# One fused kernel (depthwise convolution, shifted-window attention, MLP): an earlier centring of strip 1, an earlier bias table, fewer fillers

## The chip, the cores and the metric

The kernel runs on the 8 cores of one Trainium2 chip. Each core works on 4 of 32 images, and the cores exchange nothing. The metric is the device time of the slowest core in microseconds (us); three runs of the kernel before gave a median of 513.84 us (513.61 to 514.02). All times below are microseconds unless marked ns.

## The reference

The input x has shape (32, 56, 56, 128). What is computed, cut to what matters:

```python
x = depthwise_conv3x3(x, kernel with centre tap 0) + x          # 8 taps, plus x itself
y = layernorm(x) * norm1_w + norm1_b
win = windows(roll(y, -3))                                      # 7x7 windows: 49 tokens each
q, k, v = split_heads(win @ qkv_w.T)                            # 8 heads of 16
attn = softmax(q @ k.T * scale + bias[rel_index] + mask)        # bias from a small MLP over offsets
x = x + unwindow(attn @ v) @ proj_w.T + proj_b
z = layernorm(x) * norm2_w + norm2_b
out = x + gelu(z @ fc1_w.T + fc1_b) @ fc2_w.T + fc2_b
```

## The kernel before

**Tiling.** A core's 4 images are cut into 32 strips of 7 rows: 8 windows of 49 tokens, 392 tokens, with the 128 channels on the partitions. Every strip goes through the same stages: eight taps (`tap_0` to `tap_7`, VectorE) that end in x0; layernorm 1 (`centre_1` and `variance_1` on TensorE, `square_1`, `log_1` and `root_1` on ScalarE, `normalise_1` on VectorE, giving y); the products q, k and v on TensorE, their copies to SBUF on ScalarE and, for half of v, VectorE; `scores` on TensorE; `add_table` on VectorE, which adds the bias table to the scores out of PSUM; the softmax shared by VectorE (maxima, sums, inverses), POOL (subtract, multiply) and ScalarE (exponential); transposes, `prob_by_v`, `projection`, then layernorm 2 and the MLP. For q and k, y is split into a rounded high part (`high_1`, ScalarE) and the remainder (`low_1`, POOL), and three matmuls are summed.

**Order.** It is written out by hand. Each engine runs its own function `step(t)` for t from 0 on, and a step is a fixed list of operations, each on the strip that its offset gives: `on(tap_5, t - 2)` is tap 5 of strip t - 2. Engines work strictly in order and meet through semaphores. A number behind a name, as in `tap_5(2)`, is the strip, counted from 0.

On VectorE, step 3 ends with taps 0 to 4 of strip 2, and step 4 has `tap_5(2)`, `normalise_1(1)`, `tap_6(2)`, `add_table(0)`, `tap_7(2)`, `maxima_0(0)` and so on. Taps are in place: each waits for the one before.

**The table.** `inner_table` adds the relative bias (`bias_q`, which comes through a round trip to HBM and is copied to partitions 64 and up by L300) and the window mask (`wmask`) in four VectorE adds (L263). It is called once, in front of the first `add_table`. A second table for the bottom strips is made by POOL, one add after each of four of its steps.

**Fillers.** `warm(n)` issues n matmuls (two rows each in the trace, as 32-bit matmuls run in two passes) into a PSUM bank that nobody reads. They stand before `centre_1` of strips 1 and 2, `product_v` of strips 0 and 1, and the first `scores`.

**Waits around the change.** `product_v(n)` waits for y of strip n; `product_q(n)` for its high and low part and for `add_table(n - 1)`, whose PSUM banks it reuses; `centre_1(n)` for the last tap of strip n; `scores(n)` for the second copy of k. `normalise_1(n)` waits for rstd of strip n (`root_1`, L442).

Of the kernel before, what the change touches and what calls it, by code (L numbers as in the profile page):

```python
# [52 lines left out]
def build(nc, x, columns, pairs, qkv_centre, win_mask, late, rel_rows, out):  # L53
    with ExitStack() as ctx:
# [82 lines left out]
        def bank(name):  # L137
            return ps_all[:, BANK[name], :]

        def ps(name):  # L140
            return ps_all[:, BANK[name], 0:TOK]
# [90 lines left out]
        def on(operation, n):  # L232

            if 0 <= n < STRIPS:
                operation(n)

        STEPS = STRIPS + 74
# [8 lines left out]
        def strip_x0(n):  # L246
            return x0[:, n % X0S, :]
# [13 lines left out]
        def add_mask(eng, last, p):  # L261

            return eng.tensor_tensor(  # L263
                table[:, last, :, p * 2 * N:(p + 1) * 2 * N].rearrange("q g (e k) -> q g e k", e=2),
                bias_q[:, ::-1, :].rearrange("q k (g e) -> q g e k", e=2),
                wmask[:, last, p, :].unsqueeze(1).unsqueeze(1).broadcast_to([C, GROUPS, 2, N]), ALU.add)
# [123 lines left out]
        def _(act):  # L390
# [55 lines left out]
                act.activation(y_r[:, 0, :], y[:], ACT.Copy).then_inc(y_hi, 1)  # L446

            def copy_q(n):
                act.wait_ge(q_mm, n + 1)
                act.activation(q[:, n % 2, 0:TOK], ps("product_q"), ACT.Identity, scale=SCALE, bias=b_q[:])\  # L450
                   .then_inc(q_ready, 1)
# [89 lines left out]
            def step(t):  # L541
                on(log_1, t - 3)
                on(copy_k_odd, t - 4)
                on(root_1, t - 3)
                on(high_2, t - 6)
                on(copy_prob_t_0, t - 5)
                on(gelu_set, t - 6)
                on(copy_prob_t_1, t - 5)
                on(gelu_2, t - 6)
                on(high_1, t - 3)  # L550
                on(gelu_0, t - 6)
                on(gelu_1, t - 6)
                on(gelu_3, t - 6)
                on(attention, t - 5)
                on(log_exp_set, t - 5)
                on(copy_v_even, t - 3)
                on(exponentials_0, t - 4)
                on(copy_q, t - 3)
                on(square_2, t - 5)
                on(exponentials_1, t - 4)  # L560
                on(copy_k_even, t - 3)
                on(square_1, t - 2)
                on(log_2, t - 5)
                on(root_2, t - 5)

            for t in range(STEPS):
                step(t)

        @block.vector
        def _(dve):  # L570
# [60 lines left out]
            def inner_table():  # L631

                dve.wait_ge(mask_in, 16)
                dve.wait_ge(bias_up, 16)
                for p in range(PAIRS):
                    ins = add_mask(dve, 0, p)
                ins.then_inc(table_ready, 1)
# [28 lines left out]
            def all_scores():  # L666
                return ps_s[:, :, 0:TOK]
# [45 lines left out]

            def add_table(n):
                if n == 0:
                    inner_table()
                    dve.wait_ge(table_ready, 1)
                dve.wait_ge(s_mm, n + 1)
                if n == PER - 1:
                    dve.wait_ge(edge_table_ready, PAIRS)  # L720
                dve.tensor_tensor(soft[:, n % SOFTS, :, :], all_scores(),  # L721
                                  table[:, int(n % PER == PER - 1), :, :], ALU.add).then_inc(biased, 1)
# [50 lines left out]
            def step(t):  # L773
                on(normalise_2, t - 6)
                on(inverses_1, t - 5)
                on(tap_5, t - 2)
                on(residual_2, t - 7)
                on(normalise_1, t - 3)
                on(tap_6, t - 2)
                on(add_table, t - 4)  # L780
                on(tap_7, t - 2)
                on(maxima_0, t - 4)
                on(tap_0, t - 1)
                on(maxima_1, t - 4)
                on(tap_1, t - 1)
                on(residual_1, t - 5)
                on(copy_v_odd, t - 3)
                on(sums_0, t - 4)
                on(tap_2, t - 1)
                on(tap_3, t - 1)  # L790
                on(inverses_0, t - 4)
                on(tap_4, t - 1)
                on(sums_1, t - 4)

            offset_features()
            dve.wait_ge(columns_in, 16)
            for t in range(STEPS):
                step(t)

        @block.tensor  # L800
        def _(pe):


            def warm(times):
                for _ in range(times):
                    pe.matmul(ps_all[:, IDLE_BANK, 0:C], mean_w[:], mean_w[:], start=True, stop=True)
# [53 lines left out]
                return ins  # L860

            def centre_1(n):
                if 0 < n < 3:
                    warm(6)
                pe.wait_ge(conv_done, n + 1)
                pe.matmul(ps("centre_1"), centre, strip_x0(n), start=True, stop=True).then_inc(xc1_mm, 1)  # L866
# [17 lines left out]

            def product_v(n):
                if n < 2:
                    warm(8)
                pe.wait_ge(y_ready, n + 1)
                for w in range(PER):
                    for h in range(2):  # L890
                        ins = pe.matmul(bank("product_v")[64 * h:64 * h + N, w * 64:(w + 1) * 64], y[:, w * N:(w + 1) * N],  # L891
                                        wv[:, h, :], start=True, stop=True)
                ins.then_inc(v_mm, 1)

            def scores(n):
                if n == 0:
                    warm(4)
                pe.wait_ge(k_odd_ready, n + 1)
                after(pe, z_ready, n - 1)
                for p in range(PAIRS):  # L900
                    ins = scores_of_pair(n, p)
                ins.then_inc(s_mm, 1)
                if n == 0:
                    late_bias_products()
# [99 lines left out]
            def step(t):  # L1004
                on(transposes_3, t - 3)
                on(fc1_2, t - 4)
                on(fc1_0, t - 4)
                on(fc1_1, t - 4)
                on(fc1_3, t - 4)
                on(prob_by_v, t - 3)  # L1010
                on(product_v, t - 1)
                on(projection, t - 3)
                on(product_q, t - 1)
                on(product_k, t - 1)
                on(centre_2, t - 3)
                on(centre_1, t)
                on(fc2_0, t - 4)
                on(variance_2, t - 3)
                on(fc2_1, t - 4)
                on(variance_1, t)  # L1020
                on(fc2_2, t - 4)
                on(fc2_3, t - 4)
                on(transposes_0, t - 2)
                on(transposes_1, t - 2)
                on(scores, t - 1)
                on(transposes_2, t - 2)

            for t in range(STEPS):
                step(t)
# [63 lines left out]
```

## Time and profile before

| what | value |
|---|---|
| median of three runs | 513.84 us |
| profiled execution | 513.9 us, span of its slowest core (core 3) 512.1 us |
| spans of the eight cores | 510.1 to 512.1 us |
| busy share of the span | PE 95%, DVE 90%, ACT 89%, POOL 61% |
| chain that ended last | PE 76%, DVE 15%, issue 3%, POOL 3% |
| granted clock, mean per core | 0.983 to 0.987 |

PE is TensorE's matmuls, DVE is VectorE, ACT is ScalarE, POOL is GpSimd, SP issues the DMAs. The profiled execution's own time is 1.8 us longer than its span. The spans count from a core's first to its last instruction. The granted clock is the share of full speed (2.4 GHz) that TensorE got; 0.5 is 1.2 GHz. Over most of the span the engines stand at nine tenths or more; the first tenth of it, up to some 60 us, is where VectorE, ScalarE and TensorE still wait for each other in turn, and there the change lies.

### The profile page before, as it was taken

To read this page: it belongs to the slowest core of one execution; us is meant where nothing else is said; L and a number is where in the kernel's file an instruction comes from. 1 tells how busy PE (TensorE), PEld (TensorE's weight loads), DVE (VectorE), ACT (ScalarE), POOL (GpSimd) and SP (SyncE) were. 2 spreads that over 40 slices of the span, in tenths; PEclk is the share of its full clock that TensorE was granted. 3 is DMA by queue.
4 is the path that set the end of the run, shared out by engine and by line. 5 is a ranking of instruction groups with operands and counts; after the bars stand their busy time and mean duration, and the time that the engine had idled before them with its cause. 6 is when DMAs were issued, how large, how long until landed. Compare 5 with 4: busy or idle time off the path is not lost.

```text
span 512.1 us, 15883 instructions; the slowest of 8 cores (510.1 to 512.1 us)
## 1 busy us (share of the span) xinstructions
PE 488.2 (95%) x6916; PEld 364.0 (71%) x6916; DVE 462.8 (90%) x679; ACT 456.7 (89%) x750; POOL 312.6 (61%) x208
## 2 busy tenths in 40 slices
PE   7875899999999999999999999999999999999886
PEld 6763577777777777777777777777777777777653
DVE  6878999999999999999999999999999999986621
ACT  3325899999999999999999999999999999999974
POOL 4117777777666766677666766677666766665530
PEclk9697999999999999999999999999999999999999
DMA  7331122222112222222112222222112220000000
GB/s 186 95 127 62 62 75 79 79 77 78 49 48 79 79 77 76 79 79 77 50 46 78 79 81 73 79 77 79 53 43 78 79 85 7 19 19 18 18 17 31
DMA packets 18692, 34.21 MB, mean 67 GB/s; under 512 B 1803, under 2 KB 16830, under 8 KB 18622
## 3 DMA queue, kind: packets, MB, share of 16 engines
q1 hardware_dynamic: 18622, 33.19, 19.6%
q8 instruction: 55, 0.90, 0.7%
q14 instruction: 15, 0.12, 0.1%
HBM read 26.68 MB, written 6.43 MB: 65 GB/s over the span
## 4 chain that ended last, share of the span: by engine, by line
PE 76%; DVE 15%; issue 3%; POOL 3%; DMA 1%; ACT 1%; POOLq 0%; SPq 0%; ACTq 0%; DVEq 0%
PE ps_all L858 10%; PE ps_all L891 5%; PE ps_all L848 5%; PE ps_all L943 4%; PE ps_all L937 4%; DVE acc L657 4%; PE ps_all L870 4%; PE ps_all L866 4%; PE ps_all L991 4%; PE ps_all L947 3%; PE ps_all L951 3%; PE ps_all L1002 3%; PE ps_all L995 3%; PE ps_all L998 3%; DVE soft L721 2%
## 5 line engine op out<-in xcount | busy, mean ns | idle before, releaser
L657 DVE SCALAR_TENSOR_TENSOR acc<-x_in,columns_sb,acc 128x392 f32<-128x392 f32 (+1 forms) x192 | 134.6, 701 | 1.6
L360 POOL TENSOR_TENSOR prob<-soft,inv_den 128x784 f32<-128x784 f32 x32 | 56.7, 1770 | 75.0 <-DVE inv_den L742 75.0
L344 POOL TENSOR_TENSOR y_r<-y,y_r 128x392 fp32r<-128x392 f32 x32 | 34.0, 1062 | 76.8 <-ACT y_r L446 76.8
L858 PE MATMUL ps_all<-late_sb,prob 128*128 128x128 f32 x512 | 69.1, 279 | 2.4 <-POOL prob L360 1.1
L858 PEld LDWEIGHTS ps_all<-late_sb,prob 128*128 128x128 f32 x512 | 57.7, 142 | 19.2 <-issue 6.6
L365 POOL TENSOR_TENSOR prob<-soft,inv_den 128x784 f32<-128x784 f32 x32 | 55.4, 1731 | 13.8 <-DVE inv_den L752 13.8
L348 POOL TENSOR_TENSOR soft<-soft,neg_max 128x784 f32<-128x784 f32 x32 | 58.0, 1811 | 7.6 <-DVE neg_max L726 7.6
L721 DVE TENSOR_TENSOR soft<-ps_all,table 128x1568 f32<-128x1568 f32 x32 | 57.2, 1789 | 4.4 <-PE ps_all L848 2.3
L353 POOL TENSOR_TENSOR soft<-soft,neg_max 128x784 f32<-128x784 f32 x32 | 57.9, 1808 | 0.0
L370 POOL TENSOR_TENSOR z_r<-z,z_r 128x392 fp32r<-128x392 f32 x32 | 42.1, 1317 | 10.7 <-ACT z_r L509 10.7
L539 ACT ACT_TABLE_LOAD x32 | 41.1, 1283 | 0.6
L536 ACT ACT_TABLE_LOAD x32 | 41.1, 1283 | 0.6
L654 DVE SCALAR_TENSOR_TENSOR acc<-x_in,columns_sb 128x392 f32<-128x392 f32 (+1 forms) x32 | 37.4, 1170 | 0.7 <-DMA x_in<-in_x 0.7
L891 PE MATMUL ps_all<-wv,y 128*49 128x64 f32 x1024 | 35.3, 221 | 0.0
L870 PE MATMUL ps_all<-sq,mean_w 128*128 128x392 f32 x64 | 28.2, 524 | 6.3 <-ACT sq L434 6.3
L848 PE MATMUL ps_all<-k,q 32*49 32x98 f32 (+1 forms) x2048 | 33.6, 255 | 0.4 <-ACT k L459 0.4
L481 ACT ACTIVATE prob_t<-ps_all 128x784 f32<-128x784 f32 x32 | 26.4, 825 | 7.0 <-PE ps_all L858 7.0
L737 DVE TENSOR_REDUCE den<-soft 128x16 f32<-128x784 f32 x32 | 31.0, 970 | 1.5 <-ACT soft L471 0.6
L891 PEld LDWEIGHTS ps_all<-wv,y 128*49 128x49 f32 x1024 | 30.6, 124 | 2.4 <-issue 0.2
L759 DVE SCALAR_TENSOR_TENSOR x<-ps_all,b_proj,x 128x392 f32<-128x392 f32 x32 | 20.0, 624 | 13.5 <-PE ps_all L943 13.4
L747 DVE TENSOR_REDUCE den<-soft 128x16 f32<-128x784 f32 x32 | 30.8, 963 | 1.2 <-ACT soft L477 1.2
L937 PEld LDWEIGHTS ps_all<-prob_t,v 128*32 128x32 f32 x2048 | 25.1, 110 | 9.2 <-issue 8.0
(147 smaller groups left out, 1335.7 us busy)
## 6 DMA issues: line engine op xcount, KB each, us to landing
x_in<-in_x SPq DMA_DIRECT2D x28, 756.0 KB, 5.4
out_y<-y_out SPq DMA_DIRECT2D x32, 196.0 KB, 1.9
x_in<-in_x SPq DMA_DIRECT2D x4, 924.0 KB, 6.3
late_sb<-in_late SPq DMA_DIRECT2D x1, 640.0 KB, 5.8
qkv_centre_sb<-in_qkv_centre SPq DMA_DIRECT2D x1, 256.0 KB, 7.3
wmask<-in_win_mask SPq DMA_DIRECT2D x1, 196.0 KB, 11.1
bias_q<-rel_rows SPq DMA_DIRECT2D x7, 10.7 KB
bias_q<-bias_q SPq DMA_DIRECT2D x1, 75.0 KB
```

The costliest lines, as they stand in the source:

```text
L348: pool.tensor_tensor(half_of_soft(n, 0), half_of_soft(n, 0), per_row(neg_max, 0), ALU.add)\
L353: pool.tensor_tensor(half_of_soft(n, 1), half_of_soft(n, 1), per_row(neg_max, 1), ALU.add)\
L360: pool.tensor_tensor(prob[:, n % 2, 0 * ROWS_H:1 * ROWS_H, 0:N], half_of_soft(n, 0), per_row(inv_den, 0), ALU.mult).then_inc(prob_ready[0], 1)
L365: pool.tensor_tensor(prob[:, n % 2, 1 * ROWS_H:2 * ROWS_H, 0:N], half_of_soft(n, 1), per_row(inv_den, 1), ALU.mult).then_inc(prob_ready[1], 1)
L370: pool.tensor_tensor(z_r[:, 1, :], z[:], z_r[:, 0, :].bitcast(F32), ALU.subtract).then_inc(z_lo, 1)
L657: return dve.scalar_tensor_tensor(out=sums, in0=src(dy, dx), scalar=scale, in1=sums, op0=ALU.mult, op1=ALU.add)
L721: dve.tensor_tensor(soft[:, n % SOFTS, :, :], all_scores(), table[:, int(n % PER == PER - 1), :, :], ALU.add).then_inc(biased, 1)
L848: ins = pe.matmul(ps_s[64 * e:64 * e + queries, g, p * 2 * N:(p + 1) * 2 * N], q[at, n % 2, w * N:w * N + queries], k[at, n % 2, w, :, :]. ...
L858: ins = pe.transpose(to[:, p * 128:(p + 1) * 128], prob[:, n % 2, m:m + 2, :].rearrange("q e k -> q (e k)"), ident)
L870: pe.matmul(ps("variance_1"), mean_w[:], sq1[:], start=True, stop=True).then_inc(var1_mm, 1)
L891: ins = pe.matmul(bank("product_v")[64 * h:64 * h + N, w * 64:(w + 1) * 64], y[:, w * N:(w + 1) * N], wv[:, h, :], start=True, stop=True)
L937: ins = pe.matmul(bank("prob_by_v")[32 * g:32 * g + 32, w * N:(w + 1) * N], v[:, n % VS, w, 32 * g:32 * g + 32], prob_t[:, g, w // 2, w % ...
```

## The change

Three edits, all in the order of the first strips; every strip is computed with the same operations.

- `centre_1(1)` is taken out of its place behind `product_k(0)` and put behind `product_v(0)`; `square_1(1)` is put before `copy_q(0)` on ScalarE.
- `inner_table()` is called between `tap_4(2)` and `tap_5(2)` and no longer inside `add_table(0)`. VectorE's steps 3 and 4 are written out for that.
- `warm(8)` before `product_v` of strips 0 and 1 becomes `warm(4)`, and `warm(6)` stands only before `centre_1(2)`.

```diff
             def copy_q(n):
+                if n == 0:
+                    square_1(1)
                 act.wait_ge(q_mm, n + 1)
...
                 on(copy_k_even, t - 3)
-                on(square_1, t - 2)
+                if t != 3:
+                    on(square_1, t - 2)
...
             def add_table(n):
                 if n == 0:
-                    inner_table()
                     dve.wait_ge(table_ready, 1)
...
-            for t in range(STEPS):
+            for t in range(3):
+                step(t)
...
+            tap_3(2)
+            tap_4(2)
+            inner_table()
+            tap_5(2)
+            normalise_1(1)
+            tap_6(2)
+            add_table(0)
+            tap_7(2)
...
+            for t in range(5, STEPS):
                 step(t)
...
             def centre_1(n):
-                if 0 < n < 3:
+                if n == 2:
                     warm(6)
...
             def product_v(n):
                 if n < 2:
-                    warm(8)
+                    warm(4)
...
                 ins.then_inc(v_mm, 1)
+                if n == 0:
+                    centre_1(1)
...
-                on(centre_1, t)
+                if t != 1:
+                    on(centre_1, t)
```

VectorE from `tap_2(2)` to `tap_7(2)`, as it stood before:

```order
L657 SCALAR_TENSOR_TENSOR acc<-x_in,columns_sb,acc 128x392 [waits tap_done1]
L657 SCALAR_TENSOR_TENSOR acc<-x_in,columns_sb,acc 128x392 [waits tap_done2]
L657 SCALAR_TENSOR_TENSOR acc<-x_in,columns_sb,acc 128x392 [waits tap_done3]
L657 SCALAR_TENSOR_TENSOR acc<-x_in,columns_sb,acc 128x392 [waits tap_done4]
L705 TENSOR_TENSOR y<-ps_all,rstd1 128x392 [waits rstd1_ready]
L657 SCALAR_TENSOR_TENSOR acc<-x_in,columns_sb,acc 128x392 [waits tap_done5]
L263 TENSOR_TENSOR table<-bias_q,wmask 128x4x98 [waits bias_up,mask_in]
L263 TENSOR_TENSOR table<-bias_q,wmask 128x4x98 x3
L721 TENSOR_TENSOR soft<-ps_all,table 128x1568 [waits s_mm,table_ready]
L661 SCALAR_TENSOR_TENSOR x0<-x_in,columns_sb,acc 128x392 [waits tap_done6]
```

The same place on VectorE in the changed kernel (its lines lie two or three further down; `bias_up` and `mask_in` are the landings of the table's inputs):

```order
L660 SCALAR_TENSOR_TENSOR acc<-x_in,columns_sb,acc 128x392 [waits tap_done1]
L660 SCALAR_TENSOR_TENSOR acc<-x_in,columns_sb,acc 128x392 [waits tap_done2]
L660 SCALAR_TENSOR_TENSOR acc<-x_in,columns_sb,acc 128x392 [waits tap_done3]
L263 TENSOR_TENSOR table<-bias_q,wmask 128x4x98 [waits bias_up,mask_in]
L263 TENSOR_TENSOR table<-bias_q,wmask 128x4x98 x3
L660 SCALAR_TENSOR_TENSOR acc<-x_in,columns_sb,acc 128x392 [waits tap_done4]
L708 TENSOR_TENSOR y<-ps_all,rstd1 128x392 [waits rstd1_ready]
L660 SCALAR_TENSOR_TENSOR acc<-x_in,columns_sb,acc 128x392 [waits tap_done5]
L723 TENSOR_TENSOR soft<-ps_all,table 128x1568 [waits s_mm,table_ready]
L664 SCALAR_TENSOR_TENSOR x0<-x_in,columns_sb,acc 128x392 [waits tap_done6]
```

The four adds of the table have moved up past `normalise_1(1)` (L705, now L708) and the taps beside it; the rest keeps its order.

TensorE behind the variance of strip 0 (`product_v(0)` is L891, q and k are L875 to L883, `centre_1(1)` is L866), before:

```order
L806 MATMUL ps_all<-mean_w 128x128 x8
L891 MATMUL ps_all<-wv,y 49x64 [waits y_ready]
L891 MATMUL ps_all<-wv,y 49x64 x15
L875 MATMUL ps_all<-y_r,wqk_r 128x392 [waits y_hi]
L876 MATMUL ps_all<-y_r,wqk_r 128x392
L878 MATMUL ps_all<-y_r,wqk_r 128x392 [waits y_lo]
L881 MATMUL ps_all<-y_r,wqk_r 128x392
L882 MATMUL ps_all<-y_r,wqk_r 128x392
L883 MATMUL ps_all<-y_r,wqk_r 128x392
L806 MATMUL ps_all<-mean_w 128x128 x6
L866 MATMUL ps_all<-x0,qkv_centre_sb 128x392 [waits conv_done]
L870 MATMUL ps_all<-sq1,mean_w 128x392 [waits sq1_ready]
```

And the same place on TensorE in the changed kernel (`product_v(0)` is L922, `centre_1(1)` L897, q and k L906 to L914, `variance_1(1)` L901):

```order
L837 MATMUL ps_all<-mean_w 128x128 x4
L922 MATMUL ps_all<-wv,y 49x64 [waits y_ready]
L922 MATMUL ps_all<-wv,y 49x64 x15
L897 MATMUL ps_all<-x0,qkv_centre_sb 128x392 [waits conv_done]
L906 MATMUL ps_all<-y_r,wqk_r 128x392 [waits y_hi]
L907 MATMUL ps_all<-y_r,wqk_r 128x392
L909 MATMUL ps_all<-y_r,wqk_r 128x392 [waits y_lo]
L912 MATMUL ps_all<-y_r,wqk_r 128x392
L913 MATMUL ps_all<-y_r,wqk_r 128x392
L914 MATMUL ps_all<-y_r,wqk_r 128x392
L901 MATMUL ps_all<-sq1,mean_w 128x392 [waits sq1_ready]
```

The centring of strip 1 now stands ahead of the six products, four fillers stand where eight stood, and the six before the centring are gone. On ScalarE the square of strip 1 moves in the same way from behind the copies of q and k of strip 0 to ahead of them.

## Rows read from the trace of the kernel before

**Rows 1.** Chain of waits, core 3: start us, us, what.

```profile
14.74 1.66 PE ps_all L866 x2
...
24.30 0.18 PE ps_all L883
...
27.06 0.94 PE ps_all L870 x2
...
30.65 3.97 DVE table L263 x4
```

**Rows 2.** Timeline, VectorE, core 3: start us, us, engine, line, operation [idle before, releaser].

```profile
19.95 0.57 DVE L705 TENSOR_TENSOR y<-ps_all,rstd 128x392 f32<-128x392 f32 x1 [1.50 <-ACT rstd L442]
...
21.08 0.63 DVE L661 SCALAR_TENSOR_TENSOR x<-x_in,columns_sb,acc 128x392 f32<-128x392 f32 x1
...
24.42 2.61 DVE L657 SCALAR_TENSOR_TENSOR acc<-x_in,columns_sb,acc 128x392 f32<-128x392 f32 x4
29.63 0.57 DVE L705 TENSOR_TENSOR y<-ps_all,rstd 128x392 f32<-128x392 f32 x1 [2.60 <-ACT rstd L442]
...
34.65 1.79 DVE L721 TENSOR_TENSOR soft<-ps_all,table 128x1568 f32<-128x1568 f32 x1
...
47.46 0.57 DVE L705 TENSOR_TENSOR y<-ps_all,rstd 128x392 f32<-128x392 f32 x1 [1.04 <-ACT rstd L442]
...
49.71 1.79 DVE L721 TENSOR_TENSOR soft<-ps_all,table 128x1568 f32<-128x1568 f32 x1 [0.34 <-PE ps_all L848]
...
63.15 1.78 DVE L721 TENSOR_TENSOR soft<-ps_all,table 128x1568 f32<-128x1568 f32 x1
```

**Rows 3.** Timeline, TensorE, core 3.

```profile
18.52 3.62 PE L806 MATMUL ps_all<-mean_w 128*128 128x128 f32 x16
22.07 1.13 PE L891 MATMUL ps_all<-wv,y 128*49 128x64 f32 x32
...
25.65 0.82 PE L866 MATMUL ps_all<-x,qkv_centre_sb 128*128 128x392 f32 x2
...
29.24 1.06 PE L848 MATMUL ps_all<-k,q 32*64 32x98 f32 x64 [0.36 <-ACT k L459]
```

**Rows 4.** Timeline, VectorE, core 3, 32.6 to 33.5 us.

```profile
32.95 1.67 DVE L263 TENSOR_TENSOR table<-bias_q,wmask 128x392 f32<-128x392 f32 x2
```

**Rows 5.** Timeline, all engines, core 3 (SPq is the queue that issues DMAs).

```profile
20.17 0.87 SPq L300 DMA_DIRECT2D bias_q<-bias_q  x1
...
30.84 1.51 POOL L344 TENSOR_TENSOR y_r<-y,y_r 128x392 fp32r<-128x392 f32 x1 [8.26 <-ACT y_r L446]
```

**Rows 6.** Cores: span and mean granted clock.

```profile
core 3: 512.1 us, clock 0.983
...
core 6: 510.1 us, clock 0.987
```

**Rows 7.** Timeline, VectorE, core 6: first and third `add_table`.

```profile
32.79 1.79 DVE L721 TENSOR_TENSOR soft<-ps_all,table 128x1568 f32<-128x1568 f32 x1
...
61.20 1.78 DVE L721 TENSOR_TENSOR soft<-ps_all,table 128x1568 f32<-128x1568 f32 x1
```

**Rows 8.** Stretches, core 3: length, busy per engine, granted clock, DMA share, GB/s.

```profile
23.00:23.25 0.25, 0.25 (x9) 0.17 (x4) 0.21 (x2) 0.00 (x0) 0.00 (x0) 1.00 1.73 123
```

**Rows 9.** One line, `add_table`: count, ns min/median/max, starts, forms.

```profile
L721 DVE TENSOR_TENSOR soft<-ps_all,table x32: 1775/1791/1792, 34.6 to 479.1; 128x1568 f32<-128x1568 f32 x32
```

**Rows 10.** Timeline, VectorE, core 7: first and third `add_table`.

```profile
32.92 1.79 DVE L721 TENSOR_TENSOR soft<-ps_all,table 128x1568 f32<-128x1568 f32 x1
...
62.05 1.78 DVE L721 TENSOR_TENSOR soft<-ps_all,table 128x1568 f32<-128x1568 f32 x1
```

**Rows 11.** Stretches, core 3, half a microsecond.

```profile
42.50:43.00 0.50, 0.00 (x0) 0.00 (x0) 0.50 (x1) 0.50 (x1) 0.50 (x1) 0.65 0.00 0
```

**Rows 12.** DMA issues: count, KB, median us to landing.

```profile
wmask<-in_win_mask SPq DMA_DIRECT2D x1, 196.0 KB, 11.1
```

More of the change, by code:

```diff
@@ L796, in _ @@
             dve.wait_ge(columns_in, 16)
-            for t in range(STEPS):
+            for t in range(3):
+                step(t)
+            tap_5(1)
+            normalise_1(0)
+            tap_6(1)
+            tap_7(1)
+            tap_0(2)
+            tap_1(2)
+            copy_v_odd(0)
+            tap_2(2)
+            tap_3(2)
[6 more added lines that the diff above has]
+            tap_7(2)
+            maxima_0(0)
+            tap_0(3)
+            maxima_1(0)
+            tap_1(3)
+            copy_v_odd(1)
+            sums_0(0)
+            tap_2(3)
+            tap_3(3)
+            inverses_0(0)
+            tap_4(3)
+            sums_1(0)
+            for t in range(5, STEPS):
                 step(t)
```

## The prediction, made before the changed kernel ran

> **What bounds the kernel now.** I read the chain of waits first. In its first 63 us it is a relay, and one link is VectorE: TensorE's centring of strip 0 at 14.74, TensorE's products, then log, k and rstd of strip 1 on ScalarE, then four table adds on VectorE from 30.65 [rows 1]. So this stretch is set by what VectorE waits for and by how much it has to do behind the wait.
>
> Second, VectorE's timeline of core 3, the slowest core [rows 2]. VectorE ends tap 5 of strip 2 at 27.03 (24.42 + 2.61) and idles 2.60 until `normalise_1(1)` at 29.63, released by rstd of strip 1. Then come `tap_6(2)`, the inner table from 30.65, and `add_table(0)` at 34.65. Scores are not what the last one waits for: they run from 29.24 for 1.06 and are done by 30.3 [rows 3]. The table takes 4.00 from its start to the start of `add_table(0)`, while its last two pieces together take 1.67 [rows 4]; four at that pace are 3.34. The rest, 0.66, is a collision: POOL's `low_1(1)` runs 30.84 to 32.35 over it [rows 5].
>
> Third, does a gain there reach the end? The first scores are added at 34.65 on core 3 and at 32.79 on core 6, the third at 63.15 and 61.20, the spans are 512.1 and 510.1 [rows 2, 6, 7]. From the third add to the end that is 448.95 and 448.90: what a core has won by then, it keeps. I take the rest of the program as a fixed tail and work only on the first 63 us.
>
> **The inner table moved.** Four adds (L263) go from behind `normalise_1(1)` and `tap_6(2)` to ahead of `tap_5(2)`. No instruction is new, and behind the new place wait `tap_5(2)`, `normalise_1(1)` and `add_table(0)`. VectorE of core 3 after the change, from rows: three of the four taps from 24.42 at 0.65 each end at 26.38; four adds at 0.835 end at 29.72, as POOL has nothing there; `tap_5(2)` 0.65 gives 30.37; `normalise_1(1)` and `tap_6(2)`, 1.02 from 29.63 to 30.65 in before, give 31.39 for `add_table(0)` against 34.65. That is 3.26: the wait of 2.60 filled and the collision of 0.66 left behind.
>
> Two things must hold. First, the table's inputs: the last copy of the bias (L300) is issued at 20.17 for 0.87 [rows 5], and small packets are still moving at 23.00 to 23.25 (DMA share 1.73 at only 123 GB/s) [rows 8]; I take it as landed by about 23.5, 2.9 ahead of 26.38. Second, `low_1(1)` now starts 0.7 later, about 31.6, beside `add_table(0)` instead of the table. The add of scores took 1775 to 1792 ns in all 32 places [rows 9], so nothing on POOL lengthens it, and `tap_6(2)` ends before POOL can start, as in before. I take 0; the upper bound is POOL's whole 1.51, the lower is 0, as no row shows an add shorter than 1775 ns.
>
> **Strip 1 centred and squared earlier.** One matmul (L866) and one square (L434) change places with the q and k products and copies of strip 0; counts stay. It makes rstd of strip 1 early. In before rstd releases VectorE at 29.63; VectorE now asks for it at 30.37. So the table alone already covers that wait with 0.74 to spare, and this part is worth nothing beside it. Alone it would have been worth the 2.60.
>
> What it costs: q and k of strip 0 stand behind a centring, 0.82 at the full clock [rows 3]. They end in scores, which `add_table(0)` needs at 31.39 instead of 34.65. TensorE after the change: y at 20.52 (19.95 + 0.57), values products 1.13 from 20.6, centring 0.82 (its input, `tap_7(1)`, ends at 21.71 [rows 2]), six products 0.18 apart [rows 1], end about 23.7; variance 0.94; then, as in before from the variance's end at 28.00 to `normalise_1(1)` at 29.63, 1.63 of ScalarE: rstd at about 26.3, four us ahead of need. Scores follow by about 26.9. Value: 0.
>
> **Fewer fillers.** Four `warm` calls less before the values of strips 0 and 1 each, six less before `centre_1(1)`; each is two matmul rows. The 16 rows from 18.52 take 3.62 at the lower clock, and the values products wait behind them until 22.07 though y is ready at 20.52 [rows 2, 3]. With eight rows they end at 20.33, before y. This frees TensorE by 1.5, off VectorE's path: value 0 again. The price is the clock. If it then stayed at 1.2 GHz for the whole stretch, every TensorE row doubles: values 2.3 to 22.9, centring 1.66 (the row at 14.74 is at that clock) to 24.6, six products at 0.36 to 26.8, variance 1.66 to 28.4, ScalarE 1.63 to 30.1, still before 30.37. Scores, 2.1 from about 29.8, would end at 31.9, 0.5 after they are wanted. So the bounds of this part are 0 and 0.5; I take 0, as the doubling would have to last all through.
>
> **Sum.** 3.26 + 0 + 0. The profiled execution took 513.9 for a span of 512.1; 513.9 - 3.26 = 510.6, and the median of the runs, 513.84, less the same is 510.6 too. From the first to the third add of scores core 3 takes 28.50, core 6 28.41, core 7 29.13 [rows 2, 7, 10]; I take 28.50, with -0.1 to +0.6 for where in it the clock falls.
>
> **Rivals.**
> 1. *The clock turns against it.* The granted clock falls during 42.5 to 43.0 (0.65, from 2.4 to 1.2 GHz) with TensorE idle [rows 11]. The change adds idle ahead of that: after the late biases TensorE waits for y until 30.9 and for `add_table(0)` until 33.2, with fewer fillers between. The clock can fall sooner, or be low in another part. Core 7, 0.13 behind core 6 at the first add, is 0.85 behind at the third: that is the size, 0.6 more than core 3, and with the 0.5 of the scores 1.1, so 511.7. For it: core 7 has done it. Against: the cover on VectorE. The Trainium skill (TensorE: Matmul & The Clock Gate, section "HAM oscillation — how this bites in real kernels") says that short bursts with waits between them throttle TensorE again, so each burst starts cold; by that rule removing fillers costs time, and the trace agrees that the clock falls in a wait.
> 2. *The clock turns in its favour.* If it stays high where it now falls, VectorE's waits of 1.04 before 47.46 and 0.34 before 49.71 [rows 2] go as well: 1.4 more, 509.2. Against: TensorE's wait for `square_1(2)` remains.
> 3. *No change: TensorE absorbs it.* From 60 us on TensorE is nearly always busy; were its own work from the start the bound, filling a VectorE wait would give 0 and 513.8. For it: y of strip 1 comes 0.7 later than before. Against: the tail of 448.9 on two cores 2.0 apart.
> 4. *Slower: the table's inputs land late.* VectorE waits in order, so `tap_5(2)`, `normalise_1(1)` and the scores queue behind the copy of the bias. The mask load took 11.1 us to land [rows 12]; a copy issued at 20.17 with that landing is there at 31.27. Then the table ends at 34.61 and `add_table(0)` starts at 36.28, 1.63 later than before: 515.5. It costs from a landing after 26.38 and decides the sign from 29.64. For it: the late weights and two strips are queued right behind. Against: the packets of rows 8, and that the mask stood behind four loads issued just ahead of it.
>
> **How the numbers follow.** Forecast 0.69 (its own range 509.9 to 511.4: the stretch's -0.1 to +0.6 and 0.5 either way for which core is slowest), rival 1 0.10, rival 2 0.10, rival 3 0.06, rival 4 0.05. A measurement of this kernel can tell about 0.2%, 1.03 us, so faster means below 512.8. The forecast and rivals 1 and 2 lie there, 0.89, less 0.01 for a collision with POOL added to rival 1: 0.88. Same 0.07, slower 0.05. The range goes down to rival 2 (509.1) and up to the forecast with POOL's whole 1.51 (512.1).
>
> **What would show it.** Right: no wait of VectorE before `normalise_1(1)`; table adds back to back from about 26.4, none over 0.9; `add_table(0)` on core 3 at about 31.4, which is 11.4 after `normalise_1(0)` instead of 14.7; the third add about 59.9; the tail still 448.9. The part on early centring is wrong if rstd comes after 30.4. The fillers' part is wrong if `add_table(0)` waits for scores. The whole is wrong if the tail grows by what the start gave, or if the first table add waits for a DMA.

## The result and the profile after

The changed kernel takes 511.01 us (median of 6 runs, 510.36 to 511.30) against 513.82 us before (6 runs, 513.61 to 514.02). The ratio is 0.9943, with an interval of 0.9931 to 0.9954: faster by 0.57%; the medians differ by 2.8 us. The profiled execution took 511.2 us for a span of 509.4, on core 1. Medians here and below leave out a few executions, some 20 us or more longer, in which some cores had a mean granted clock under 0.94.

The page's chain by engine:

```profile
PE 75%; DVE 15%; issue 3%; POOL 3%; DMA 1%; ACT 1%; POOLq 0%; SPq 0%; ACTq 0%; DVEq 0%
```

Averages over the whole program have hardly moved; the mean granted clock of the slowest core is 0.979, where it was 0.983 [rows 6]. VectorE's timeline on core 1 of the changed kernel is the answer to [rows 2] and [rows 4] (start, length, engine, line, operation, and in brackets the idle time ahead of it with what ended it):

```profile
20.09 0.57 DVE L708 TENSOR_TENSOR y<-ps_all,rstd 128x392 f32<-128x392 f32 x1 [1.50 <-ACT rstd L442]
...
26.43 3.25 DVE L263 TENSOR_TENSOR table<-bias_q,wmask 128x392 f32<-128x392 f32 x4
29.58 0.64 DVE L660 SCALAR_TENSOR_TENSOR acc<-x_in,columns_sb,acc 128x392 f32<-128x392 f32 x1
30.25 0.57 DVE L708 TENSOR_TENSOR y<-ps_all,rstd 128x392 f32<-128x392 f32 x1
...
31.27 1.78 DVE L723 TENSOR_TENSOR soft<-ps_all,table 128x1568 f32<-128x1568 f32 x1
...
46.34 1.79 DVE L723 TENSOR_TENSOR soft<-ps_all,table 128x1568 f32<-128x1568 f32 x1 [1.51 <-PE ps_all L879]
...
60.40 1.78 DVE L723 TENSOR_TENSOR soft<-ps_all,table 128x1568 f32<-128x1568 f32 x1
```

`normalise_1(1)` (30.25) has no wait ahead of it any more, and the four table adds take 3.25 together. From `normalise_1(0)` to the first add of scores it is 11.18, where core 3 had 14.70 before; over all eight cores 11.17 to 11.20 against 13.81 to 14.87. Below, this stretch is called the first segment, the one from the first to the third add the middle, and what follows the tail. For the slowest cores of the two profiles:

| | start of `normalise_1(0)` | first segment | middle | tail | span |
|---|---|---|---|---|---|
| before, core 3 | 19.95 | 14.70 | 28.50 | 448.95 | 512.1 |
| after, core 1 | 20.09 | 11.18 | 29.13 | 449.00 | 509.4 |
| difference | +0.14 | -3.52 | +0.63 | +0.05 | -2.70 |

So the start gave 3.5, the tail kept it, and the middle took 0.6 back.

The other engines of core 1 at the places that the prediction speaks of:

```profile
18.66 1.92 PE L837 MATMUL ps_all<-mean_w 128*128 128x128 f32 x8
20.71 1.10 PE L922 MATMUL ps_all<-wv,y 128*49 128x64 f32 x32
...
25.65 0.52 ACT L442 ACTIVATE rstd<-lnv 128x392 f32<-128x392 f32 x1
25.81 1.06 PE L879 MATMUL ps_all<-k,q 32*64 32x98 f32 x64 [0.36 <-ACT k L461]
...
31.46 1.02 POOL L344 TENSOR_TENSOR y_r<-y,y_r 128x392 fp32r<-128x392 f32 x1 [8.74 <-ACT y_r L446]
```

Eight filler rows end at 20.58, before the values products begin; rstd of strip 1 is there at 26.17, four us before it is wanted; the first scores end at 26.87. POOL's `low_1(1)` now lies beside the add of scores and takes 1.02, where it took 1.51 beside the table [rows 5].

Where the middle of core 1 loses its 0.63 is seen against core 0 of the same execution, whose middle is 28.49. Both need 15.05 to 15.07 to the second add; from there to the third it is 14.06 on core 1 and 13.44 on core 0. TensorE's odd transposes (L889) and the products behind them, core 0 and then core 1:

```profile
45.23 1.09 PE L889 MATMUL ps_all<-late_sb,prob 128*128 128x128 f32 x8
47.37 0.92 PE L970 MATMUL ps_all<-prob_t,v 128*32 128x49 f32 x64 [1.04 <-DVE soft L723]
...
46.16 1.97 PE L889 MATMUL ps_all<-late_sb,prob 128*128 128x128 f32 x8
49.04 0.92 PE L970 MATMUL ps_all<-prob_t,v 128*32 128x49 f32 x64 [0.91 <-ACT prob_t L489]
51.95 0.63 DVE L761 SCALAR_TENSOR_TENSOR x<-ps_all,b_proj,x 128x392 f32<-128x392 f32 x1 [0.46 <-PE ps_all L976]
53.78 0.97 DVE L739 TENSOR_REDUCE den<-soft 128x16 f32<-128x784 f32 x1 [0.47 <-ACT soft L473]
```

The transposes take 1.97 on core 1 and 1.09 on core 0; the products with v start 2.70 behind the second add instead of 1.94, and VectorE then waits 0.46 and 0.47 in places where core 0 doesn't wait. The wait of TensorE ahead of it, and the stretches of core 1 (length; busy time of PE, PEld, DVE, ACT and POOL with counts; granted clock; DMA share; GB/s), show the clock in it; the last row is of core 0:

```profile
40.76 1.28 PE L901 MATMUL ps_all<-sq,mean_w 128*128 128x392 f32 x2 [3.71 <-ACT sq L434]
...
29.00:29.50 0.50, 0.07 (x1) 0.00 (x0) 0.50 (x1) 0.00 (x0) 0.00 (x0) 1.00 1.03 387
...
31.00:31.50 0.50, 0.50 (x12) 0.50 (x12) 0.50 (x2) 0.38 (x1) 0.04 (x1) 0.50 0.00 0
...
34.50:35.00 0.50, 0.50 (x6) 0.50 (x5) 0.50 (x2) 0.00 (x0) 0.46 (x1) 1.00 0.00 0
...
41.00:41.50 0.50, 0.50 (x2) 0.05 (x1) 0.50 (x2) 0.00 (x0) 0.50 (x1) 0.69 0.00 0
...
48.00:48.50 0.50, 0.13 (x1) 0.00 (x0) 0.50 (x2) 0.34 (x1) 0.00 (x0) 0.99 0.00 0
...
45.00:45.50 0.50, 0.50 (x19) 0.28 (x4) 0.17 (x2) 0.00 (x0) 0.00 (x0) 0.86 0.00 0
```

At 29.0 TensorE idles at the full clock, at 31.0 it is busy at 1.2 GHz. The clock is back at 2.4 GHz by 34.5; TensorE then waits 3.71 for a square, and right behind that wait, during 41.0 to 41.5, the clock falls and is back only by 48. On core 0 it is back during 45.0 to 45.5 (0.86), ahead of most of the odd transposes. So where in the middle the low clock lies seems to set its length; e6 to e8 put that to the test.

### The profile page after: what moved, and what is told of

Read it like the earlier page. It is cut to its first block, busy times and chain, and to the rows that moved or that the text cites. A ratio compares the mean times of both kernels' runs of the same rounds, so it can differ in the third digit from the quotient of the medians.

```text
span 509.4 us, 15827 instructions; the slowest of 8 cores (507.7 to 509.4 us)
## 1 busy us (share of the span) xinstructions
PE 487.3 (96%) x6888; PEld 363.4 (71%) x6888; DVE 460.9 (90%) x679; ACT 456.7 (90%) x750; POOL 312.6 (61%) x208
## 3 DMA queue, kind: packets, MB, share of 16 engines
HBM read 26.68 MB, written 6.43 MB: 65 GB/s over the span
## 4 chain that ended last, share of the span: by engine, by line
PE 75%; DVE 15%; issue 3%; POOL 3%; DMA 1%; ACT 1%; POOLq 0%; SPq 0%; ACTq 0%; DVEq 0%
PE ps_all L889 11%; PE ps_all L879 5%; PE ps_all L922 5%; DVE acc L660 5%; PE ps_all L976 4%; PE ps_all L970 4%; PE ps_all L1024 4%; PE ps_all L901 3%; PE ps_all L897 3%; PE ps_all L980 3%; PE ps_all L984 3%; PE ps_all L1035 3%; PE ps_all L1028 3%; PE ps_all L1031 3%; PE ps_all L997 2%
## 5 line engine op out<-in xcount | busy, mean ns | idle before, releaser
L889 PE MATMUL ps_all<-late_sb,prob 128*128 128x128 f32 x512 | 70.0, 281 | 2.8 <-POOL prob L360 1.5
L889 PEld LDWEIGHTS ps_all<-late_sb,prob 128*128 128x128 f32 x512 | 58.4, 143 | 19.3 <-issue 6.9
L922 PE MATMUL ps_all<-wv,y 128*49 128x64 f32 x1024 | 36.1, 224 | 1.9 <-DVE y L708 1.8
L922 PEld LDWEIGHTS ps_all<-wv,y 128*49 128x49 f32 x1024 | 31.3, 126 | 4.4 <-DVE y L708 2.4
L901 PE MATMUL ps_all<-sq,mean_w 128*128 128x392 f32 x64 | 27.7, 516 | 5.2 <-ACT sq L434 5.2
```

Source lines behind the costliest of these rows:

```text
L889: ins = pe.transpose(to[:, p * 128:(p + 1) * 128], prob[:, n % 2, m:m + 2, :].rearrange("q e k -> q (e k)"), ident)
L901: pe.matmul(ps("variance_1"), mean_w[:], sq1[:], start=True, stop=True).then_inc(var1_mm, 1)
```

## The experiments

The theory was the prediction's own: the table's move does all the work, since it both fills the wait for rstd and gets out of POOL's way, and the other two are worth nothing beside it. The rivals: that early centring or fewer fillers carry the gain, and that the clock decides. Ten kernels were run. Where a diff is against the changed kernel, it says so; the others are against the kernel before.

### Each edit alone

`e1_table_only`: the table's new place, and nothing else.

```diff
             def add_table(n):
                 if n == 0:
-                    inner_table()
...
             tap_4(2)
+            inner_table()
             tap_5(2)
```

> The kernel before with one of the three edits: the inner table between tap 4 and tap 5 of strip 2. Theory A (one wait, three substitutes): the table fills VectorE's wait of 2.60 for rstd of strip 1 and leaves the collision of 0.66 with POOL, so it gains 3.26 by itself: 510.6, and within 0.5 us of the changed kernel (511.0); no wait before normalise_1(1), table adds 3.3 in all. Theory B (the parts add up: the earlier centring removes the wait, the table only the collision): 0.66, so 513.2.

Measured: 511.24, ratio 0.9946 (0.9934 to 0.9958). First segments 11.16 to 11.21. This is the changed kernel's time within the interval: the table alone gives the whole gain. Cores 0 and 2 start alike (19.16 and 19.15) and differ in the middle alone, as their adds show, and behind them one stretch of each with its granted clock (1.00 and 0.50):

```profile
30.37 1.79 DVE L720 TENSOR_TENSOR soft<-ps_all,table 128x1568 f32<-128x1568 f32 x1
43.94 1.79 DVE L720 TENSOR_TENSOR soft<-ps_all,table 128x1568 f32<-128x1568 f32 x1
57.43 1.78 DVE L720 TENSOR_TENSOR soft<-ps_all,table 128x1568 f32<-128x1568 f32 x1
...
30.35 1.78 DVE L720 TENSOR_TENSOR soft<-ps_all,table 128x1568 f32<-128x1568 f32 x1
45.41 1.79 DVE L720 TENSOR_TENSOR soft<-ps_all,table 128x1568 f32<-128x1568 f32 x1 [1.50 <-PE ps_all L876]
60.45 1.78 DVE L720 TENSOR_TENSOR soft<-ps_all,table 128x1568 f32<-128x1568 f32 x1
...
44.00:45.00 1.00, 0.93 (x8) 0.69 (x7) 1.00 (x1) 0.04 (x1) 1.00 (x1) 1.00 0.06 16
...
44.00:45.00 1.00, 1.00 (x64) 0.98 (x48) 0.00 (x0) 0.65 (x1) 0.98 (x1) 0.50 0.00 0
```

Equal up to the first add, then 27.06 against 30.10: halves of 13.5 or of 15.05. Three us lie between cores that run the same program. Core 0 is the only one of the eight whose clock stays at 1.00 all through the middle; core 2 has the longest low stretch, from 41 to 51.

`e2_centre_only`: strip 1 centred and squared early, without the six fillers ahead of it; the table stays in `add_table(0)`, the eights stay.

```diff
             def copy_q(n):
+                if n == 0:
+                    square_1(1)
...
             def centre_1(n):
-                if 0 < n < 3:
+                if n == 2:
                     warm(6)
...
             def product_v(n):
...
+                if n == 0:
+                    centre_1(1)
```

> The kernel before with the centring and square of strip 1 moved ahead of q and k, and the six fillers that stood before that centring gone; eight fillers before each product_v stay, the table stays inside add_table(0). Theory A: values end at 23.2, centring 24.0, six products 25.1, variance 26.0, rstd ready 1.63 later, about 27.7 on a core like core 3 of before; VectorE's wait shrinks from 2.60 to 0.65, the collision of the table with POOL (an add of 1.58) stays: gain 1.95, 511.9. Theory B: the whole wait goes, 2.60: 511.2.

`e3_fillers_only`: only the fillers.

```diff
             def centre_1(n):
-                if 0 < n < 3:
+                if n == 2:
                     warm(6)
...
             def product_v(n):
                 if n < 2:
-                    warm(8)
+                    warm(4)
```

> The kernel before with four fillers instead of eight before product_v of strips 0 and 1 and none before centre_1(1); nothing is moved. Theory A: the fillers themselves stood in the way. Values start at 20.6 instead of 22.07, q and k end at 23.4 behind POOL's low part (22.6), centring 24.1, variance 25.7, rstd 27.3: VectorE's wait falls from 2.60 to 0.3, gain 2.3, 511.5. Clock theory (fillers are needed to bring TensorE to 2.4 GHz): the values and products run at half rate, nothing is gained or it is slower, 513.8 or more.

Measured: e2 512.47, ratio 0.9972 (0.9962 to 0.9982); e3 512.43, 0.9972 (0.9961 to 0.9983). Both gain about 1.4, both less than expected. VectorE on their slowest cores, core 6 of e2 and core 0 of e3:

```profile
27.41 0.57 DVE L708 TENSOR_TENSOR y<-ps_all,rstd 128x392 f32<-128x392 f32 x1 [0.34 <-ACT rstd L442]
28.43 3.97 DVE L263 TENSOR_TENSOR table<-bias_q,wmask 128x392 f32<-128x392 f32 x4
...
27.64 0.57 DVE L705 TENSOR_TENSOR y<-ps_all,rstd 128x392 f32<-128x392 f32 x1 [0.59 <-ACT rstd L442]
28.66 3.94 DVE L263 TENSOR_TENSOR table<-bias_q,wmask 128x392 f32<-128x392 f32 x4
```

Either edit takes most of the wait away: 0.34 and 0.59 are left of 2.60. The table still takes 3.94 to 3.97 on these two, so the collision stays. First segments are 12.13 to 12.46 and 12.48 to 12.68, so 2.0 to 2.2 better on these cores than the 14.70 of core 3 before, and what then fails to reach the end is again the middle, 29.13 on both. For e2's core 6 against core 3 before: 0.02 of start, -2.24, +0.63 and +0.19 of tail are -1.40, the difference of the spans (510.7 and 512.1).

What the two runs share is that the six fillers ahead of `centre_1(1)` are gone. On core 3 of the kernel before they stood right ahead of the centring at 25.65 [rows 3]:

```profile
24.31 1.50 PE L806 MATMUL ps_all<-mean_w 128*128 128x128 f32 x12
```

That is 1.34 of TensorE's time. No run moves the centring and keeps these six, so how much of e2's gain the reordering brings by itself is not shown.

### Two edits together

`e4_table_and_centre` is the changed kernel with its eight fillers back.

```diff
             def product_v(n):
                 if n < 2:
-                    warm(4)
+                    warm(8)
```

> The changed kernel with eight fillers again before product_v of strips 0 and 1 (the only difference). Theory A: VectorE is covered until 30.4 and the eight fillers end at 22.1, so no difference: within 0.5 us of the changed kernel, 510.6 to 511.1. Clock theory: with the fillers back the low stretch of the clock comes once per core and not twice as on core 1 of the changed kernel (29.13 from the first to the third add of scores instead of 28.5): 0.5 faster than the changed kernel, about 510.5, and a narrower spread. Fillers in the way: slower by up to 1.5, 512.5.

Measured: 510.92, ratio 0.9941 (0.9929 to 0.9952), first segments 11.18 to 11.20. Halving those fillers is worth nothing that can be measured beside the rest. It does move the clock: two profiles of the changed kernel (the first and e10's) show a granted clock of 0.50 before 36 us on eight of 16 cores, that of e4 on none. Yet three cores of e4 have a middle of 29.08 to 29.12 all the same, so the early low stretch is not what makes it long.

`e9_without_table` is the changed kernel with the table back in its old place.

```diff
             tap_4(2)
-            inner_table()
             tap_5(2)
...
             def add_table(n):
                 if n == 0:
+                    inner_table()
```

> The changed kernel with the inner table back inside add_table(0); the earlier centring and the fewer fillers stay. Theory A (the wait of 2.60 can go in any of three ways, but only the table's new place avoids the collision with POOL's low part of strip 1): no wait before normalise_1(1), one table add of about 1.58 again, four adds of 3.95 instead of 3.25; first add of scores 11.9 after normalise_1(0) against 11.2 of the changed kernel and 14.7 of the kernel before, so 0.7 slower than the changed kernel: 511.7. Theory B (the table's place carries the wait, the other edits nothing): near the kernel before, 513 or more.

Measured: 512.19, ratio 0.9969 (0.9957 to 0.9980). VectorE on its slowest core, core 0:

```profile
27.06 0.57 DVE L708 TENSOR_TENSOR y<-ps_all,rstd 128x392 f32<-128x392 f32 x1
28.08 3.92 DVE L263 TENSOR_TENSOR table<-bias_q,wmask 128x392 f32<-128x392 f32 x4
32.04 1.79 DVE L724 TENSOR_TENSOR soft<-ps_all,table 128x1568 f32<-128x1568 f32 x1
```

The wait is gone, as rstd comes early, and the first segment is still 12.11 instead of 11.18. This is 0.9 slower than e10, the same kernel with the table moved. Of the 0.93, 0.67 is the collision (3.92 against 3.25). Another 0.14 is the step behind the table: the next operation starts 0.10 before the table's end on core 1 of the changed kernel (29.58), and 0.04 behind it here. The last 0.12 lies in what else stands between `normalise_1(0)` and `normalise_1(1)`, 7.13 here and 7.01 there. The edits thus share one wait, which each of the runs above removes for the most part, and only the table's new place removes the collision too.

`e10_after_again` is the changed kernel once more, beside e9 on the same chip.

> The changed kernel itself once more on the same chip, as the neighbour that the run without the table is compared with: 511.0, first add of scores 11.2 after normalise_1(0), and from there to the third add 28.3 to 29.1 depending on where the clock falls.

Measured: 511.30, ratio 0.9949 (0.9936 to 0.9962). First segments 11.16 to 11.20 again. Cores with a middle of 29.11 to 29.13 were four here (one in the first profile, one in the kernel before): which cores meet it changes from one execution to the next.

### Is VectorE's next wait worth as much?

With the table moved, 1.50 of waiting is left ahead of `normalise_1(0)`, for rstd of strip 0. `e5_taps_ahead` puts two taps of strip 1 in front of it (against the changed kernel):

```diff
             tap_5(1)
-            normalise_1(0)
             tap_6(1)
             tap_7(1)
+            normalise_1(0)
             tap_0(2)
```

> The changed kernel with tap 6 and tap 7 of strip 1 ahead of normalise_1(0), where VectorE waits 1.50 for rstd of strip 0. Theory A (the first 31 us are VectorE's own chain, whatever fills its waits counts in full): the two taps (0.65 and 0.54) fill 1.2 of that wait, and the next tap no longer meets POOL's low part at its full length (1.38 before), 0.7 more: 1.9 from normalise_1(0) to the first add of scores, 9.3 instead of 11.2, and 509.1 against 511.0. TensorE theory (strip 0's products and strip 1's rstd, at 25.6 to 26.2, take over as the bound): first add not before 29.5, gain 1.2 or less, 509.8 or more.

Measured: 509.56, ratio 0.9914 (0.9899 to 0.9929): about 1.5 better than the changed kernel. The wait falls to 0.18 and the first segment to 9.27 to 10.05. Its slowest core, core 6, has 9.74:

```profile
19.81 0.57 DVE L708 TENSOR_TENSOR y<-ps_all,rstd 128x392 f32<-128x392 f32 x1 [0.18 <-ACT rstd L442]
...
22.12 0.70 DVE L714 COPY v<-ps_all 49x512 f32<-49x512 f32 x1 [0.54 <-PE ps_all L922]
...
29.55 1.78 DVE L723 TENSOR_TENSOR soft<-ps_all,table 128x1568 f32<-128x1568 f32 x1
```

A new wait has come up, 0.54 for the values of strip 0: VectorE reaches their copy sooner than TensorE has made them. So the expected 1.9 is met in full only on the three cores without this wait (first segments of 9.27 to 9.29); on the other five the wait is 0.27 to 0.87 and the segment 9.46 to 10.05.

### Does the middle belong to the clock?

If the low clock makes the middle 28.5 to 29.1 long, matmuls that nobody reads, put where TensorE idles there, should shorten it. `e6_fillers_var2` adds one set to e5:

```diff
             def variance_1(n):
+                if n == 2:
+                    warm(14)
```

> The same as the run with the taps ahead, plus fourteen fillers in front of the variance of strip 2, where TensorE idles about 4 us. Clock theory (the 27.1 to 30.1 that cores take from the first to the third add of scores depend on where the clock is low): the clock stays at 2.4 GHz through that idle time on most cores, the stretch falls from 28.5 (29.1 on the slowest) to about 27.1: 1.4 to 2.0 faster than without, 507.3. Against: where the clock is already low when the fillers start they last 6.3 instead of 3.5 and hold the variance up, up to 2 slower on such a core, 511.

Measured: 508.49, ratio 0.9893 (0.9877 to 0.9910). Cores divide: a middle of 27.06 to 27.12 on three, of 28.48 to 28.50 on the other five, which still wait 0.90 to 1.50 for the second scores: on these the clock falls all the same, between 40 and 41 instead of between 36 and 39 as in e5. So the gain over e5 is 1.1, where 1.4 to 2.0 was expected. Two cores also show what the prediction's fourth rival described, core 7 with 0.23 and core 1 with 0.60. VectorE, SP's queue and TensorE on core 1:

```profile
22.71 0.69 DVE L714 COPY v<-ps_all 49x512 f32<-49x512 f32 x1 [0.93 <-PE ps_all L924]
25.99 3.26 DVE L263 TENSOR_TENSOR table<-bias_q,wmask 128x392 f32<-128x392 f32 x4 [0.60 <-DMA bias_q<-bias_q]
20.16 0.87 SPq L300 DMA_DIRECT2D bias_q<-bias_q  x1
20.65 1.95 PE L924 MATMUL ps_all<-wv,y 128*49 128x64 f32 x32
```

The table waits 0.60 for the copy of the bias, which landed 5.8 after its issue. The values products take 1.95, at the lower clock, and v is 0.93 late.

`e7_taps_and_fillers` has two more sets, ahead of q of strip 1 and among the transposes of strip 0:

```diff
             def product_q(n):
+                if n == 1:
+                    warm(3)
...
             def transposes_0(n):
                 if n == 0:
+                    warm(4)
```

> The run with the taps ahead, plus fillers in three idle places of TensorE: three before q of strip 1, fourteen before the variance of strip 2, four before the first transposes. Clock theory: no low stretch between 25 and 60 us on any core, 27.1 from the first to the third add, 507.2, narrower than with the fourteen alone. Against: four fillers before the transposes are longer than the idle time there (1.0) and delay them: 508 or more.

Measured: 507.65, ratio 0.9877 (0.9857 to 0.9897). The middle is 26.99 to 27.00 on all eight cores, as here on the slowest, core 3:

```profile
30.07 1.78 DVE L723 TENSOR_TENSOR soft<-ps_all,table 128x1568 f32<-128x1568 f32 x1
...
57.07 1.78 DVE L723 TENSOR_TENSOR soft<-ps_all,table 128x1568 f32<-128x1568 f32 x1
```

From 32 us to the third add no core of e7 has a granted clock under 1.00. This is the best kernel of the study, 3.4 us ahead of the changed one.

`e8_fillers_after` has these three sets of fillers and e5's order of taps undone, so it is the changed kernel and fillers.

> The changed kernel plus the same three sets of fillers and nothing else. Clock theory: the first add of scores stays at 11.2 after normalise_1(0), the stretch from it to the third falls from 28.5 (29.1 on the slowest core) to about 27.1: 509.2 against 511.0, which also gives back the 0.4 by which the changed kernel missed the forecast. If the clock in that stretch were not what spreads the cores: 511.0.

Measured: 508.93, ratio 0.9903 (0.9888 to 0.9918): 2.1 better than the changed kernel by nothing but added matmuls. TensorE and one stretch on core 0, where the middle is 27.00:

```profile
35.82 3.29 PE L837 MATMUL ps_all<-mean_w 128*128 128x128 f32 x28
40.23 0.93 PE L903 MATMUL ps_all<-sq,mean_w 128*128 128x392 f32 x2 [1.12 <-ACT sq L434]
...
43.18 1.03 PE L879 MATMUL ps_all<-k,q 32*49 32x98 f32 x64
...
43.00:43.50 0.50, 0.50 (x32) 0.34 (x34) 0.50 (x2) 0.22 (x1) 0.50 (x1) 1.00 0.00 0
```

The scores of the second strip take 1.03 here and 1.59 on core 1 of the changed kernel, and the clock stands at 1.00 there, as it does on core 0 all through the middle. Two cores, 3 and 6, keep a middle of 28.11 and 28.12, and core 3 is the slowest. There the clock is already low when q and k of strip 1 are made:

```profile
33.00:33.50 0.50, 0.50 (x3) 0.50 (x3) 0.50 (x2) 0.00 (x0) 0.00 (x0) 0.50 0.00 0
...
37.64 3.29 PE L837 MATMUL ps_all<-mean_w 128*128 128x128 f32 x28
40.76 0.82 PE L903 MATMUL ps_all<-sq,mean_w 128*128 128x392 f32 x2
43.23 0.57 DVE L708 TENSOR_TENSOR y<-ps_all,rstd 128x392 f32<-128x392 f32 x1 [1.19 <-ACT rstd L442]
```

The six filler rows ahead of q and the products behind them are slow, so the 28 filler rows start 7.37 after the first add instead of 5.08, and the variance of strip 2 has to wait for them: it starts 10.49 after the first add instead of 9.49 on core 0, and VectorE waits 1.19 for the rstd that comes of it. A filler set that is cover on six cores is in the way on two.

## Why the prediction came out as it did

It forecast 510.6 and its likeliest case's own range was 509.9 to 511.4; 511.01 was measured, 0.4 above. (The two spreads that it names, -0.1 to +0.6 and 0.5 either way, add up to 510.0 to 511.7; the measured time lies in both ranges.) That the total came so near is in part luck: the table gave 0.26 more than forecast, and start, middle and tail of the slowest core took 0.82 more. Point by point:

- **The table's move, 3.26: right in mechanism, and 0.26 too small.** The wait is gone, no table add is over 0.9, nothing on POOL collides. The first segment was put at 11.44 and is 11.18: the table starts 6.34 after `normalise_1(0)` (6.43 predicted), and table and `tap_5(2)` take 3.82 together (3.99), as the table starts before the tap ahead of it ends and `tap_5(2)` before the table does (26.43 + 3.25 is 29.68, and the tap starts at 29.58). e1 and e9 show that this edit does it, e9 that 0.67 of it is the collision.
- **The middle, 28.50: the term that was mis-sized.** It measured 29.13 on the slowest core, at the end of the stated -0.1 to +0.6. With the start 0.14 later and the tail 0.05 longer, less the 0.26, this is the 0.56 by which the span (509.4) lies above the forecast's (508.84). The error is that of a single value for something that differs by core: a core with 29.13 was in the trace before [rows 10], but it was one that starts early, with `normalise_1(0)` at 19.11. With eight cores, one that has the long middle along with a late start sets the time. Whether that is likelier after the change is not shown: two profiles of the changed kernel have one and four such middles, the one of the kernel before has one.
- **The first rival, the clock turning against it: its mechanism was there, but the change is not shown to have cost anything by it.** On cores 1, 3 and 7 of the changed kernel the clock falls between 30 and 33, where the prediction saw TensorE wait for y with fewer fillers around, and e4 shows that this comes with the fewer fillers. Core 1 also has the 0.63. But cores 3 and 7 have a middle of 28.50 and 28.48 with the early low stretch, and three cores of e4 have 29.08 to 29.12 without it. The 0.5 for the scores did not come either, as they ran in 1.06.
- **Early centring worth 0 beside the table: right.** e1 and the changed kernel, which differ by the centring and the fillers together, agree within their intervals. rstd of strip 1 came at 26.17 (26.3 predicted) and the scores ended at 26.87 (26.9).
- **"Alone it would have been worth the 2.60": wrong.** e2 gained 1.4, and with the six fillers gone too. Part of the wait stays on the slowest core (0.34), and the first segment's 2.24 met the long middle, as said above.
- **Fewer fillers worth 0: right beside the table (e4), and incomplete.** The text put what they free "off VectorE's path". In the kernel before it was not: e3 shows that taking fillers away alone brings rstd forward and removes 2.0 of the 2.60, although the values products on its core 0 then take 1.95 at the lower clock instead of 1.13. Beside the table, which fills that wait anyway, nothing of it is left to win.
- **`low_1(1)` doesn't lengthen the add of scores: right.** 1.78 in the trace, with POOL at 1.02 beside it. The Trainium skill (SBUF — State Buffer, section "Who interferes with whom") says that a VectorE instruction with two inputs in SBUF contends with a GpSimd instruction that reads SBUF, and that one with at most one such input does not, leaving aside certain modes of VectorE. The trace agrees: the table adds, both inputs in SBUF, took 3.92 to 3.98 beside POOL and 3.23 to 3.27 without; the add of scores, one input from PSUM, is not touched.
- **The table's inputs on time: right in result, with less to spare than said.** The copy was taken as landed by 23.5. No core of e1, e4, e10 or the changed kernel waited for it, as their first segments are all 11.16 to 11.21. But core 1 of e6 shows a landing 5.8 after the issue, and on core 1 of the changed kernel the copy is issued at 19.95 and the table starts 6.48 after that: 0.65 to spare, not 2.9, had it landed as late there. The fourth rival was a matter of the start time, and it comes true in part on two cores of e6, where the table begins earlier.
- **The tail of 448.9: right.** 448.7 to 449.1 in every profile of the study. The third rival, TensorE absorbing the gain, is out, and e7 shows that the 6 us won in its first 57 us reach the end.
- **The second rival, the clock in its favour:** not met on any core of the changed kernel (the shortest middle is 28.34), but it was real: core 0 of e1 had it unaided (27.06), and e7 and e8 bring it about. The Trainium skill (TensorE: Matmul & The Clock Gate, section "HAM oscillation — how this bites in real kernels") says that bursts with waits between them start cold each time. The traces agree in that the clock falls in or right behind TensorE's waits (from 38.0 on core 0 of the changed kernel, in a wait of 4.24; from 41.0 on core 1, behind the one of 3.71) and that filling them kept it at 1.00 on core 0 of e8. That removing fillers costs time, which the prediction drew from it, no run showed for the fillers removed here (e3 and e4); the ones worth having stand at other places.

What stays open: why the low clock falls where it does: core 1 of the changed kernel had it from 31 and from 41, core 0 once, from 38. The runs show what it costs in the middle, and that neither the kernel nor the number of the core alone settles it. Nor does every low stretch cost time: cores 4 and 5 of e8 had one between 29 and 35, and core 5 of e7 one between 28 and 32, with a middle of 26.99 to 27.00.

## What to carry to other kernels

When several edits aim at one wait, price them together: the wait can be won only once, and beside the best edit the others are worth nothing until the next wait. Work that depends on nothing late belongs in the wait, and away from an engine whose accesses slow it; check its inputs' landing for the next step too. Where short stages run in relay, look at each core's halves, as one that differed by 3 us between cores of one program was here a matter of TensorE's clock, and put fillers where TensorE idles ahead of a stage that others wait for, not ahead of a stage that is itself late.

## What was not expected of the hardware

- The length of the middle keeps near a few values on most cores: 27.0, 28.1, 28.5, 29.1 and 30.1. Its halves vary more: 28.5 is 15.05 and 13.44 on core 0 of the changed kernel, 14.93 and 13.57 on core 3. Cores of a single execution of e1 took 27.06 and 30.10.
- With fillers at three places all eight cores of e7 had 26.99 to 27.00, where e5, the same kernel without them, had 28.50 to 29.08: 1.5 to 2.1 us for 42 matmul rows.
- The collision lengthens both sides: POOL's operation takes 1.51 beside the table adds and 1.02 beside an add that reads PSUM, and the four table adds 3.92 to 3.98 instead of 3.25.
- The same small copy, issued at the same place of the program, kept a VectorE instruction waiting on one core of e6 until 5.8 after its issue, on another for 0.23, and on the other six not at all.
